# A graph network on one core: sums, node update and next tables in one pipeline by chunks, with tables stored split

## What was changed

Between the unit loops of two layers there is now one pipeline by chunks of four buckets: each round of it transposes chunk j, starts the update of chunk j-1, ends that of chunk j-2, and forms the next layer's tables of chunk j-3 (in the last layer the output product and most of the layer norm). Both tables are split into three bf16 parts before they are stored, so a row has 384 bytes instead of 256; the ranges (`tab_b`), the bucket's source rows (`rows`), the gathered leftover rows and the spilled rows are read as parts and used as they land. Half of the range loads and all of the `rows` loads are issued by ScalarE. The leftover pass stands ahead of the unit loop, beside the range loads, and sums into an array of its own. The weights of all layers are loaded once, before the sort, `pick_t` and `lane1_t` are laid out in pairs of tiles, and the four layers are unrolled.

```diff
-    src_table = nc.dram_tensor("src_table", (N, EH), F32).ap()
-    dst_table = nc.dram_tensor("dst_table", (N, EH), F32).ap()
+    src_parts = nc.dram_tensor("src_parts", (N + 2 * NT, 3 * EH), BF16).ap()
+    dst_parts = nc.dram_tensor("dst_parts", (N, 3 * EH), BF16).ap()
...
-        pick_t = sb("pick_t", [P, 2, P, TPQ], BF16)
+        pick_t = sb("pick_t", [P, 2, PPQ, P, 2], BF16)
...
+        def load_windows(eng, engines, w):
...
+            for k in range(QW):
+                eng.dma_start(tab_b[:, w * QW + k, :, :].rearrange("p k e -> p (k e)"),
+                              dst_parts[bass.ds(first[k], P), :]).then_inc(win_in[w], DMA)
...
-                for g in range(NG):
-                    sp.wait_ge(tab_sum, l * NG + g + 1)
-                    for k, d in enumerate((src_table, dst_table)):
-                        sp.dma_start(d[g * GT * NT:(g + 1) * GT * NT, :].rearrange("(i p) e -> p i e", p=NT),
-                                     tab_f[0:NT, g % 2, :, k * EH:(k + 1) * EH]).then_inc(table_out[g % 2], DMA)
...
+                for k in range(NCH):
+                    (b0, nb), s = chunk(k), k % SLOTS
+                    sp.wait_ge(tab_lo, l * NCH + k + 1)
+                    for c, d in enumerate((src_parts, dst_parts)):
+                        sp.dma_start(d[b0 * NT:(b0 + nb) * NT, :].rearrange("(i p) e -> p i e", p=NT),
+                                     tab_s[0:NT, s, :, :, :].rearrange("p (i c) k e -> p i c (k e)", c=2)[:, 0:nb, c, :]
+                                     ).then_inc(table_out[s], DMA)
+                wait_tables_out(sp, l)
+                for w in range(0, NW, 2):
+                    load_windows(sp, SP_ONLY, w)
...
-                        V.tensor_tensor(pick_t[:, s, :, 0:tiles], lane1_t[:, :, 0:tiles],
-                                        bc(recv[:, bass.ds(2 * i3 + b, 1), u:u + tiles].rearrange("p o t -> p (o t)"),
-                                           [P, P, tiles], 1), ALU.is_equal).then_inc(pick_t_ready[s], 1)
+                        V.tensor_tensor(pick_t[:, s, 0:tiles // 2, :, :], bc(lane1_t[:, :, :], [P, tiles // 2, P, 2], 1),
+                                        bc(recv[:, bass.ds(2 * i3 + b, 1), u:u + tiles].rearrange("p o (k w) -> p (o k) w", w=2),
+                                           [P, tiles // 2, P, 2], 2), ALU.is_equal).then_inc(pick_t_ready[s], 1)
...
+                agg_whole(0)
+                for j in range(NCH + 4):
+                    if j + 1 < NCH:
+                        agg_whole(j + 1)
+                    if j < NCH:
+                        w = CHUNKS[j][1]
+                        v.wait_ge(agg_tr, done(l * NCH + j + 1))
...
+                        V.tensor_copy(aggT[:, j % 3, 0:w].rearrange("p (i c) -> p i c", c=NT),
+                                      psum[0:EH, j % 2, :].rearrange("p (i c) -> p i c", c=P)[:, 0:w // NT, 0:NT]
+                                      ).then_inc(aggT_ready, 1)
+                    if 0 <= j - 2 < NCH:
+                        k = j - 2
+                        n0, w = CHUNKS[k]
+                        v.wait_ge(upd_ps, l * NCH + k + 1)
+                        V.scalar_tensor_tensor(hT[:, n0:n0 + w], psum[:, 6 + k % 2, 0:w], c2_sb[:, l:l + 1], hT[:, n0:n0 + w],
+                                               ALU.add, ALU.add).then_inc(h_ready, w // NT)
+                    if 0 <= j - 3 < NCH and l + 1 < L:
+                        table_sum(l + 1, j - 3)
+                    if 0 <= j - 4 < NCH and l + 1 < L:
+                        table_rest(l + 1, j - 4)
...
+            for l in range(L):
+                wait_tables_out(act, l)
...
                 def bucket_rows(i, b):
-                    A.copy(rows[0:NT, b, :, :], tab_a[0:NT, bass.ds(2 * i + b, 1), :, :]
-                           .rearrange("p o k e -> p (o k) e")).then_inc(rows_ready[b], 1)
+                    act.dma_start(rows[0:NT, b, :, :].rearrange("p k e -> p (k e)"),
+                                  src_parts[bass.ds((2 * i + b) * NT, NT), :]).then_inc(rows_ready[b], DMA)
...
+                for w in range(1, NW, 2):
+                    load_windows(act, ACT_ONLY, w)
+                with act.Fori(0, n_trips) as j:
+                    it = l * n_trips + j
+                    act.wait_ge(g_pre, done(it + 1))
+                    act.wait_ge(g_z, done(it))
+                    A.activation(s1[0:EH, 0, 0:P], pre_ps[0:EH, 0, 0:P], ACT.Silu).then_inc(g_s1, 1)
...
+                for j in range(NCH + 3):
+                    if j < NCH:
+                        b0, nb = chunk(j)
+                        pe.wait_ge(agg_set, l * NCH + j + 1)
+                        if j >= 2:
+                            pe.wait_ge(aggT_ready, l * NCH + j - 1)
+                        for i in range(nb):
+                            last = mm(psum[0:EH, j % 2, i * P:i * P + NT], agg[0:NT, b0 + i, :], ident[0:NT, 0:NT])
+                        last.then_inc(agg_tr, 1)
+                    if 0 <= j - 1 < NCH:
+                        k = j - 1
...
+                        mm(at, m1h_sb[:, l, :], hT[:, n0:n0 + w], stop=False)
+                        pe.wait_ge(aggT_ready, l * NCH + k + 1)
+                        mm(at, m1a_sb[:, l, :], aggT[:, k % 3, 0:w], start=False).then_inc(u_ps_ready, 1)
+                    if 0 <= j - 2 < NCH:
+                        k = j - 2
+                        n0, w = CHUNKS[k]
+                        pe.wait_ge(u_ready, l * NCH + k + 1)
...
+                        mm(psum[:, 6 + k % 2, 0:w], m2_sb[:, l, :], u_sb[:, k % 2, 0:w]).then_inc(upd_ps, 1)
+                    if 0 <= j - 3 < NCH and l + 1 < L:
+                        table(l + 1, j - 3)
```

More of the change, by code:

```diff
@@ L131, in build_gnn @@
         b_in_sb = sb("b_in_sb", [H, 1], F32)
[L132 to L146, removed]
+        w1_sb = sb("w1_sb", [H, L, P], F32)
+        b1_bc = sb("b1_bc", [P, L, P], F32)
+        w2_sb = sb("w2_sb", [P, L, P], F32)
+        b2_bc = sb("b2_bc", [P, L, EH], F32)
+        b2_hi = sb("b2_hi", [P, L, EH], BF16)
+        b2_mid = sb("b2_mid", [P, L, EH], BF16)
+        b2_r1 = sb("b2_r1", [P, L, EH], F32)
+        b2_parts = sb("b2_parts", [P, L, TPQ, EH], BF16)
+        m1h_sb = sb("m1h_sb", [H, L, H], F32)
+        m1a_sb = sb("m1a_sb", [EH, L, H], F32)
+        c1_sb = sb("c1_sb", [H, L], F32)
+        m2_sb = sb("m2_sb", [H, L, H], F32)
+        c2_sb = sb("c2_sb", [H, L], F32)
         W_out_sb = sb("W_out_sb", [H, F], F32)
@@ L347, in over_units, with chunk, through, wait_tables_out @@
                 step(NI, n, last=True)
[L349 to L353, removed]
+        def chunk(k):
+            n0, w = CHUNKS[k]
+            return n0 // NT, w // NT
+        def through(k):
+            return sum(chunk(k))
+        def wait_tables_out(eng, l):
+            for s in range(SLOTS):
+                uses = sum(k % SLOTS == s for k in range(NCH))
+                eng.wait_ge(table_out[s], 2 * DMA * uses * (l + 1))
+        def load_windows(eng, engines, w):
+            eng.sem_inc(turn, 1)
+            _, first = nc.values_load_multi_w_load_instructions(
+                nq_i[0:1, w * QW:(w + 1) * QW], engines=engines, min_val=0, max_val=N - P,
+                skip_runtime_bounds_check_because="a receiver is 0 to N - 1, and the smaller of it and N - P is stored")
+            for k in range(QW):
+                eng.dma_start(tab_b[:, w * QW + k, :, :].rearrange("p k e -> p (k e)"),
+                              dst_parts[bass.ds(first[k], P), :]).then_inc(win_in[w], DMA)
         def wait_gathered(eng, odd, n):
@@ L395, in _ @@
             n_trips = sp.value_load(trips[0:1, 0:1], min_val=1, max_val=NC)
[L396 to L403, removed]
+            for l in range(L):
+                pair, odd = l // 2, l % 2
+                if l:
+                    wait_gathered(sp, 1 - odd, ((l - 1) // 2 + 1) * (n_trips + 1))
+                    sp.sem_inc(turn, 1)
                 sp.dma_start(g_idx[:, :], records[0:P, :]).then_inc(g_idx_in, DMA)
@@ L416, in _ @@
                     ids(0, n)
[L417 to L422, removed]
@@ new lines, in _ @@
+                wait_tables_out(sp, l)
+                for w in range(0, NW, 2):
+                    load_windows(sp, SP_ONLY, w)
+                with sp.Fori(0, n_trips) as j:
+                    sp.wait_ge(g_read, done(l * n_trips + j + 1))
+                    wait_gathered(sp, odd, pair * (n_trips + 1) + j + 1)
+                    sp.dma_start(g_idx[:, :], records[bass.ds((j + 1) * P, P), :]).then_inc(g_idx_in, DMA)
+                if l == L - 1:
+                    sp.wait_ge(g_sum, done(NGC * L * n_trips))
+                    sp.sem_inc(turn, 1)
+                    sp.dma_start(x_fin[0:NT, :, :], x_v).then_inc(x_back, DMA)
@@ L446, in _ @@
                             ids(i, n)
[L447 to L458, removed]
+            wait_gathered(sp, (L - 1) % 2, ((L - 1) // 2 + 1) * (n_trips + 1))
```

(194 more changed lines are left out.)

315 lines of the change are left out of this document (97 added, 218 removed).

## The program it belongs to

```python
x [6250, 64] f32; src, dst [206250] i32, sorted by dst; L = 4 layers, hidden 128, edge width 64
h = x @ W_in + b_in
for w1, b1, w2, b2, m1, c1, m2, c2 in layers:
    m = concat([h[src], h[dst]], 1)
    m = silu(silu(m @ w1 + b1) @ w2 + b2)
    agg = segment_sum(m, src, 6250)
    z = silu(concat([h, agg], 1) @ m1 + c1)
    h = h + z @ m2 + c2
out = layernorm(x + h @ W_out + b_out)
```

## The kernel as it stood

| | |
|---|---|
| time, median of 3 (range) | 4528.36 us (4527.72 to 4533.59) |
| profiled execution: time, span | 4532.55 us, 4530.7 us |
| TensorE busy; weight loads | 3802.3 us (84%); 3175.3 us (70%) |
| VectorE, ScalarE, GpSimd busy | 79%, 42%, 8% |
| chain that ended last | TensorE 73%, issue 12%, VectorE 10%, GpSimd 2%, DMA 2% |
| granted TensorE clock, mean | 0.907 of full |
| `pick_t` comparison on VectorE, 128x1024 | 1000 times, 631 ns each |
| `rows` copy on ScalarE, 125x192, in the unit loop | 342 ns each |
| HBM traffic | 493 MB read, 18 MB written |

### Profiler output for the unedited kernel

One profiled execution on the slowest core, in us unless ns is written; L12 is line 12 of the kernel. 1 busy time (PEld: TensorE's weight loads), 2 busy tenths in 40 slices (PEclk: granted clock), 3 DMA queues, 4 the chain that ended last, 5 costly groups with the idle time before them and its releaser, 6 DMA issues.

```text
span 4530.7 us, 152680 instructions
## 1 busy us (share of the span) xinstructions
PE 3802.3 (84%) x61334; PEld 3175.3 (70%) x61934; DVE 3592.7 (79%) x6196; ACT 1883.5 (42%) x3570; POOL 383.1 (8%) x518
## 2 busy tenths in 40 slices
PE   4666614999999939999999669999998399999994
PEld 3344413888888628888887358888885388888872
DVE  3899964999999629999998369999995399999973
ACT  1000003555555325555554145555552255555530
POOL 1000001000000020000000010000000200000000
PEclk8677756999999969999999789999999699999996
DMA  2000013554555224455554144554551345555531
GB/s 59 1 1 1 1 33 96 154 153 152 153 153 151 78 64 149 153 153 153 152 152 122 43 117 152 152 153 153 151 153 47 89 153 151 152 153 153 153 89 29
DMA packets 408932, 512.61 MB, mean 113 GB/s; under 512 B 141932, under 2 KB 199309, under 8 KB 408717
## 3 DMA queue, kind: packets, MB, share of 16 engines
q1 hardware_dynamic: 396917, 501.52, 37.1%
q0 software_dynamic: 7040, 7.10, 1.2%
q10 hardware_dynamic: 4860, 2.48, 0.2%
HBM read 493.12 MB, written 17.82 MB: 113 GB/s over the span
## 4 chain that ended last, share of the span: by engine, by line
PE 73%; issue 12%; DVE 10%; POOL 2%; DMA 2%; ACTq 1%; ACT 0%; POOLq 0%; DVEq 0%; SPq 0%
PE psum L1052 73%; DVE osd L666 2%; DVE a_i L661 2%; DVE picks L678 2%; DVE oh L634 1%; ACTq L933 1%; POOL tab_a L514 1%; POOL tab_b L519 1%; DMA aggT<-in_x_dram 0%; DMA gath<-dst_table,g_idx 0%; DMA spill_g<-dst_table,spill_at 0%; DMA records<-rec,pos_i 0%; DVE recv L712 0%; POOL gath L498 0%; DVE idx L676 0%
## 5 line engine op out<-in xcount | busy, mean ns | idle before, releaser
L1017 ACT ACTIVATE msg<-psum 128x512 f32<-128x512 f32 (+1 forms) x1000 | 554.4, 554 | 1077.4 <-PE psum L1052 1077.4
L1052 PE MATMUL psum<-w_sb,s 128*128 128x128 f32 x7208 | 968.8, 275 | 32.9 <-ACT s L1034 1.1
L1052 PEld LDWEIGHTS psum<-w_sb,s 128*128 128x128 f32 x7208 | 948.3, 192 | 22.3 <-ACT s L1034 1.6
L1052 PE MATMUL psum<-pick,rows 125*64 125x512 bf16 (+1 forms) x6000 | 778.6, 367 | 217.6 <-ACT rows L998 217.6
L1052 PEld LDWEIGHTS psum<-pick,tab_b 128*64 128x64 bf16 x36000 | 840.5, 113 | 164.7 <-issue 1.0
L1052 PE MATMUL psum<-pick,tab_b 128*64 128x80 bf16 (+5 forms) x36000 | 859.1, 199 | 0.0
L1052 PE MATMUL psum<-msg,pick_t 128*128 128x192 bf16 x7200 | 817.4, 254 | 12.0 <-DVE msg L855 12.0
L850 DVE TENSOR_TENSOR msg_r<-msg 128x512 f32<-128x512 f32 (+1 forms) x1000 | 635.3, 635 | 209.8 <-ACT msg L1021 202.5
L825 DVE TENSOR_SCALAR pick<-ids_bc,part 128x2048 bf16<-128x2048 bf16 (+1 forms) x1000 | 699.8, 700 | 47.0 <-DMA ids_bc<-dst_rows_d 42.6
L1007 ACT ACTIVATE s<-psum 128x512 f32<-128x512 f32 (+1 forms) x1000 | 557.7, 558 | 323.5 <-PE psum L1052 323.0
L1052 PEld LDWEIGHTS psum<-msg,pick_t 128*128 128x128 bf16 x7200 | 637.9, 147 | 51.2 <-issue 13.3
(11 more groups left out here) (227 smaller groups left out, 2452.8 us busy)
## 6 DMA issues: line engine op xcount, KB each, us to landing
ids_bc<-src_rows_d SPq DMA_DIRECT2D x800, 256.0 KB, 3.1
ids_bc<-dst_rows_d SPq DMA_DIRECT2D x800, 256.0 KB, 3.6
ids_bc<-src_rows_d SPq DMA_DIRECT2D x200, 128.0 KB, 2.7
ids_bc<-dst_rows_d SPq DMA_DIRECT2D x200, 128.0 KB, 3.0
msg<-dst_table SPq DMA_DIRECT2D x216, 32.0 KB, 1.7
src_table<-pick SPq DMA_DIRECT2D x40, 156.2 KB
dst_table<-pick SPq DMA_DIRECT2D x40, 156.2 KB
spill_g<-dst_table,spill_at POOLq DMA_INDIRECT x200, 3.1
```

What stands on the lines that cost most here:

```text
L1017: A.activation(msg[:, s, 0:tiles, :].rearrange("p t e -> p (t e)"), z_ps[:, s, 0:tiles * EH], ACT.Silu).then_inc(msg_set, 1)
L1052: return nc.tensor.matmul(o, a, b, start=start, stop=stop)
```

## Timing with the edit

New time over old: 0.9606, so faster.

The changed kernel takes 4350.45 us (median of 4 runs, 4340.73 to 4360.58) where the kernel before takes 4528.04: a ratio of 0.9606 (95% interval 0.9576 to 0.9635), 178 us less. The profiled execution of after took 4358.96 us, its span is 4357.2 us.

A forecast was written before the change was run, and what follows sets the result against it. TensorE was taken to pace the unit loops, left unchanged; savings of 129 us in three gaps, 50 at the end and 5 in the first layer sum to 184, rounded down to 178: 4350 us, 8 times in 10 between 4305 and 4410.

The forecast's parts named there:

- The unit loop keeps its length (0 us): Inside a layer TensorE sets the pace, busy 198 of 200 us; the change leaves that loop nearly alone, at its present length.
- A gap shrinks by 43 us: Between layers' unit loops: transposes, update and next tables run together, 120 us instead of 163, three times, 129 us saved.
- the end of the pipeline: Between layers, the last chunk's splits and store: put at 9 us of the pipeline's 85 us.
- TensorE's own work, with the fill: Between layers: about 58 us of TensorE work at full clock, plus 10 us for the fill.
- the 35 us for range loads and leftover pass: Before a layer's first unit: ScalarE issues 24 loads at some 0.75 us, then serves the leftover pass; about 35 us.
- The end shrinks by 50 us: After the last loop: 143 us become about 92, without leftover pass, layer norm by chunks, output stored in halves.
- The reload of x was said to be hidden: At the kernel's end: the reload of x is hidden, one part of the 50 us saved there.
- The first layer gains 5 us: First layer's tables and ranges: little gain, 5 us, since the store grows by half and the leftover pass moves there.
- ScalarE's issues hold the leftover pass: Before the first unit: ScalarE issues 24 loads, some 0.75 us each, before serving the leftover pass; within about 35 us.
- The rival, a `pick_t` comparison at half speed: VectorE in the unit loop: 0.63 us doubled overruns its slack by 0.35 us, 1000 times, about 4700 us; chance of slower 0.05.

## Review

### Why the total was right and three of its four terms were not

The main cause of the gain is that the next tables are formed and stored while TensorE still does the node update. With the tables put back behind the update and all else of the change kept, a gap between two layers takes 148.8 us; with them inside it takes 118.0, and before the change it took 151.6 on average. So 92 of the 101 us gained in the three gaps come from this overlap, and the kernel without it takes 4447 us instead of 4350. What the overlap hides are mostly the stores: 4.8 MB at 90 GB/s is 53 us (an estimate from the sizes and the measured pace), where the table products are 13 us of TensorE.

The rest of the change is worth only 3 us a gap. In the first gap, before the change and with the tables put back behind the update: leftover pass and ranges went from 59 us (17 and 42) to 34, since the ranges are read back ready and the leftover pass stands beside the loads. But the tables' stage, with its stores, went from 43 us to 61, since a row has 384 instead of 256 bytes and nothing hides them, and transposes and update from 49 us to 54.

The forecast of 4350 us met the measured 4350.45 by errors that cancel, and by luck: the four executions took 4341, 4342, 4359 and 4361 us, and none took 4350. It had four terms, 0 for the unit loops, 129 for the three gaps, 50 for the end and 5 for the first layer, together 184, taken as 178. By the two profiles they were 30.4, 100.9, 50.7 and a loss of 8.4 us, together 173.5. Point by point:

- **The unit loop keeps its length (0 us).** This step failed: the loops lost 30.4 us. Two things lie in it. The layout of `pick_t`, which the forecast weighed only as a danger for VectorE, shortened TensorE's weight load from 147 to 98 ns; this layout alone in the old kernel took 48 us out of the four loops, and the kernel took 4479 us instead of 4523. On the other side the last loop was 25 us longer than the others. The Trainium skill ("SBUF — State Buffer", section on Door 1, the DMA port swizzle) states that SBUF has lines of 16 bytes and that an access pattern needs at least two hits a line for full bandwidth. A step of 8 bf16 is one element a line, a step of 2 is four, and the two durations agree with it.
- **A gap shrinks by 43 us.** The sign and the mechanism were right, the size was 33.6 us. The term that was mis-sized is the end of the pipeline, from TensorE's last product to the first range load: put at 9 us, it took 19, because the stores were still in arrears when the last product was done. TensorE's own work, with the fill, was put at 68 us (58 and 10) and took 66 from the last sum on, and the 35 us for range loads and leftover pass were 33.6. (The 163 us from which the forecast started run from the last full unit to the next; from the last sum to the first row selection it is 151.)
- **The end shrinks by 50 us.** It was 50.7. Before, the end held the leftover pass (16 us), a wait of 19.4 us for x, and output and layer norm behind each other (41 us). The reload of x was said to be hidden; it left the end and came back in the last unit loop as 16.5 us, since the id rows wait in the same queue behind its 1.6 MB. That is a cost which the forecast lacked, with the 8.0 us of GpSimd's addition; without both, the last loop took 783.4 us like the others and the kernel 4331 us.
- **The first layer gains 5 us.** This step failed: it lost 8.4. The forecast named the larger stores but gave them no price; there nothing hides them, and they grew by half. When each was split into 112 and 13 partitions this stretch fell by 28.5 us.
- **ScalarE's issues hold the leftover pass.** The forecast had this in its 35 us. With ScalarE's two silus of this pass ahead of its range loads, a gap was 13.4 us shorter and the kernel took 4315 us. The loops gave 9.7 us back in all: in the second layer the same issues, 16.9 us of them, then held the first unit's silu, and TensorE waited 4.8 us for it.
- **The rival, a `pick_t` comparison at half speed,** did not come: 632 ns against 631. What was set against it, a comparison in the sort with the new layout at 2408 ns for 4320 elements, is 0.56 ns an element; `pick_t`'s 1024 elements took 0.68 us, 0.67 ns an element. So the two rates were not the same, but the faster one had the layout in question.

The stores' pace of 90 GB/s belonged to stores of 125 partitions. The same bytes as 112 and 13 went at 197 GB/s and brought the kernel to 4304 us. The Trainium skill ("DMA: Bandwidth & Descriptors", section "Why a DMA increments its semaphore by 16 and not by 1") has a DMA spread over the largest number of engines up to 16 that divides the slowest dimension of both sides: 5 for 125, 16 for 112, 13 for 13. The direction agrees, and so do the packets under way at a time, 5 most often before the split and 15 or 16 after it; the rate rose by a factor of 2.1 and not of 3. Which engine moved a packet no row here names.

### What to carry to other kernels

When stages are merged into a pipeline, look first for the transfer that the old order left alone: here the overlap was worth 31 us a gap, mostly for the stores that it hid, as TensorE's table products are 13 us. Before transfers are hidden, ask whether their shape is slow: splitting 125 partitions into 112 and 13 gave 47 us for a few lines. And an engine's own DMA issues stand ahead of its next computation, and a large reload ahead of the small transfers behind it in the queue, so put each where its queue has nothing urgent.

### What the hardware showed that was not expected

- A weight load of 128x128 bf16 takes 147 ns with elements 16 bytes apart and 98 ns with elements 4 bytes apart, and in the stream of unit loops that is about 7 ns a matmul (12 us a loop over 1800 sums, with this layout alone in the old kernel).
- A VectorE comparison of bf16 against a constant per partition, 0.75 us by itself, took 7.74 us beside a GpSimd addition of 6.95 us that began 0.2 us after it; without that addition it took 0.76 at most. TensorE then ran dry for 5.3 us, and the granted clock read 0.50 from 4212 to 4216 us. By the Trainium skill ("SBUF — State Buffer", "SBUF: two separate sides") the two engines share a port pair as an exclusive lock. This agrees with the long comparison, which ended 0.6 us after the addition did, though it began first by the trace.
- DMA issues of range loads took about 0.7 us each on ScalarE (24 in 16.6 us), register loads included, and whatever stood behind them on ScalarE waited: the leftover pass's silu 13.4 us, or with that silu put first, the first unit's.
- Reading x back and storing the tables both ran at 90 to 92 GB/s, both with 125 partitions.
